# A decoder with a two-way scan on eight cores: all rows of C spread by DMA, and spare jobs one or two steps later

**Trace summary.** The page is one execution under the profiler, slowest core; times in us unless marked ns, Lnnn a source line. Parts: engine busy times, 40 slices in busy tenths (PEclk is TensorE's granted clock), DMA queues, the critical chain, the costliest instruction groups (busy, mean ns, idle before and its releaser), DMA issues.

```text
span 204.7 us, 3539 instructions; the slowest of 8 cores (204.1 to 204.7 us)
## 1 busy us (share of the span) xinstructions
PE 185.6 (91%) x1307; PEld 143.1 (70%) x1307; DVE 149.8 (73%) x238; ACT 135.1 (66%) x326; POOL 107.1 (52%) x114
## 2 busy tenths in 40 slices
PE   7677898999897999999999999999879999969994
PEld 5455666897787788898988786676555578446573
DVE  3279459999989799999999547963796455585522
ACT  3383699994799999999979323354487234484171
POOL 1500049999999969999999941400233020062020
PEclk9999999999999999999999999999999999999999
DMA  5380499999350004000000000000000000000001
GB/s 119 73 258 18 58 241 322 355 347 305 138 131 0 2 3 120 35 0 3 0 0 3 0 0 0 5 0 0 0 3 0 2 3 0 0 0 0 3 0 51
DMA packets 2802, 13.30 MB, mean 65 GB/s; under 512 B 330, under 2 KB 994, under 8 KB 2530
## 3 DMA queue, kind: packets, MB, share of 16 engines
q1 hardware_dynamic: 2786, 13.09, 22.0%
HBM read 12.80 MB, written 0.29 MB: 64 GB/s over the span
## 4 chain that ended last, share of the span: by engine, by line
PE 39%; POOL 21%; DVE 13%; ACT 13%; issue 9%; DMA 3%; SPq 0%; DVEq 0%; POOLq 0%; ACTq 0%
POOL ro_region L439 13%; POOL inject L427 6%; DMA inproj_sb<-inproj_dram 3%; ACT soft_region L634 3%; PE ps L1219 3%; PE ps L993 2%; PE ps L974 2%; DVE xc_region L1452 2%; PE ps L864 2%; PE ps L1294 2%; ACT delta_region L690 2%; PE ps L1341 2%; PE ps L1077 2%; DVE x_sb L1589 2%; PE ps L860 2%
## 5 line engine op out<-in xcount | busy, mean ns | idle before, releaser
L439 POOL TENSOR_TENSOR ro_region<-state,b_region 128x1024 f32<-128x1024 f32 x20 | 47.5, 2394 | 0.7 <-DVE state L1496 0.4
L634 ACT ACTIVATE soft_region<-delta_region,a_neg 128x255 f32<-128x255 f32 x96 | 40.7, 520 | 0.0
L1496 DVE TENSOR_TENSOR_SCAN state<-soft_region,ps 128x1024 f32<-128x1024 f32 x16 | 36.0, 2273 | 2.3 <-ACT soft_region L634 1.5
L974 PE MATMUL ps<-head_sb,inject 128*128 128x128 f32 x256 | 33.9, 275 | 1.5 <-DVE state L1496 1.1
L993 PE MATMUL ps<-head_sb,ro_region 128*128 128x128 f32 x256 | 33.5, 274 | 0.2 <-POOL ro_region L439 0.2
L974 PEld LDWEIGHTS ps<-head_sb,inject 128*128 128x128 f32 x256 | 28.7, 141 | 6.2 <-issue 3.8
L993 PEld LDWEIGHTS ps<-head_sb,ro_region 128*128 128x128 f32 x256 | 28.5, 141 | 3.2 <-issue 2.0
L427 POOL TENSOR_SCALAR inject<-inproj_sb,bt 128x512 f32<-128x512 f32 x34 | 23.3, 707 | 0.1
L481 POOL TENSOR_TENSOR x_sb<-x_sb,rows 128x512 f32<-128x512 f32 x4 | 5.2, 1294 | 33.3 <-DVE ro_region L1571 19.2
L1496 DVE TENSOR_TENSOR_SCAN state<-b_region,ps 128x1024 f32<-128x1024 f32 (+1 forms) x9 | 18.3, 2038 | 0.8 <-PE ps L974 0.7
L565 ACT ACTIVATE inject<-inproj_sb,bt 128x512 f32<-128x512 f32 x28 | 18.9, 736 | 0.0
(11 more groups left out here) (279 smaller groups left out, 349.5 us busy)
## 6 DMA issues: line engine op xcount, KB each, us to landing
layers_sb<-layers_dram SPq DMA_DIRECT2D x1, 4072.0 KB, 30.4
context_sb<-context_dram SPq DMA_DIRECT2D x1, 2517.0 KB, 19.0
b_region<-c_scratch SPq DMA_DIRECT2D x2, 768.0 KB, 8.0
inproj_sb<-inproj_dram SPq DMA_DIRECT2D x2, 512.0 KB, 6.8
b_region<-c_scratch SPq DMA_DIRECT2D x2, 512.0 KB, 6.3
proj_sb<-proj_dram SPq DMA_DIRECT2D x2, 256.0 KB, 4.3
b_region<-c_scratch SPq DMA_DIRECT2D x2, 256.0 KB, 4.6
rows<-rows_dram SPq DMA_DIRECT2D x1, 512.0 KB, 30.2
```

The lines of the kernel that those rows point to most:

```text
L439: pool.tensor_tensor(chunks(readout[:, step % RO, :]), chunks(state[step % HBUF]), c_rows[:, n:n + 1, :].broadcast_to([P, CH, SEQ]), ALU.m ...
L634: last = act.activation(chunks(decay[step % DBUF])[:, c, lo:hi], chunks(delta[d])[:, c, lo:hi], ACT.Exp, scale=a_neg[:, d, at:at + 1])
L974: last = pe.transpose(INJECT[step % 2][:, c * SEQ + t * P:c * SEQ + (t + 1) * P], inject[:, step % INJ, t * DIN + c * P:t * DIN + (c + 1) ...
L1496: dve.tensor_tensor_scan(state[step % HBUF][:, lo:hi][:, way], decay[step % DBUF][:, lo:hi][:, way], INJECT[step % 2][:, lo:hi][:, way], 0 ...
```

**Timings so far.**

| | before |
|---|---|
| median of three runs | 208.07 us |
| profiled execution, its own time | 206.82 us |
| its span, slowest of 8 cores | 204.7 us |
| busy: TensorE / Vector / ScalarE / GpSimd | 185.6 / 149.8 / 135.1 / 107.1 us |
| granted TensorE clock, all cores | 0.999 to 1.000 |
| HBM read / written | 12.80 / 0.29 MB |

**Task.**

```python
dA = jnp.exp(jnp.einsum('bdl,dn->lbdn', delta, A))
dBu = jnp.einsum('bdl,bnl,bdl->lbdn', delta, Bm, x)
Ct = jnp.transpose(Cm, (2, 0, 1))
def step(h, inp):
    dA_l, dBu_l, C_l = inp
    h = dA_l * h + dBu_l
    return (h, jnp.einsum('bdn,bn->bd', h, C_l))
_, ys = jax.lax.scan(step, h0, (dA, dBu, Ct))
```

**Patch.** All 16 rows of C of each direction go to DRAM and come back spread over the partitions by DMA; the Vector engine's four stand in a new SBUF tile, `c_rows_dve`, which takes the place of the PSUM row as second operand of its readouts. Their load is the second of the first direction's four and the last of the second direction's. TensorE no longer spreads any row. The tile v1 moves into the region of the states, which is free by then. The spare jobs from qb on move one or two steps later.

```diff
--- before.py
+++ after.py
@@ -42,7 +42,7 @@
 
 ACT_STEPS = ((3, 5, 7, 9, 11, 13, 15), (2, 4, 6, 8, 10, 12, 14))
 NPOOL = NSTATE - len(DVE_STEPS[0])
-C_GROUPS = ((0, 2), (2, 6), (6, NPOOL))
+C_GROUPS = ((0, 2), (NPOOL, NSTATE), (2, 6), (6, NPOOL))
 INJ, HBUF, RO, DBUF = 3, 4, 3, 4
 LAG = 3
 D_STEPS = (2, 3, 5, 7)
@@ -149,12 +149,12 @@
 
 
 SEMAPHORES = """x_in head_in in_x_in in_z_in proj_in_0 proj_in_1 context_in layers_in rows_in mask_in
-    c_rows_0 c_rows_1 c_rows_2 c_stored out_stored b1_split b1_turned b1_saved
+    c_rows_0 c_rows_1 c_rows_2 c_rows_3 c_stored out_stored b1_split b1_turned b1_saved
     consts pads diag_ready a_exped a_ready
     m_moments m_var m_rstd m_normed m_turned norm_t_saved
     inproj_mm z_mm z_saved conv_first conv_step conv_sum xc_ready xproj_mm xdbl_saved
     bt_mm bt_saved du_turned du_t_saved dt_mm delta_ready du_ready strip
-    decay_ready inject_pool inject_act injected scanned c_mm read_dve read_pool y_summed
+    decay_ready inject_pool inject_act injected scanned read_dve read_pool y_summed
     spare_mm spare_saved gate_ready gated gated_turned gated_act gated_dve k1c_mm k1c_saved v1c_saved k1c_turned k1c_t_saved outproj_mm
     c_moments c_var c_rstd c_shifted c_normed gq_scaled c_ss c_ms c_rms k1c_normed
     stats moments var rstd normed turned turned_act turned_dve
@@ -213,6 +213,8 @@
 
         state = [state_region[:, k * W:(k + 1) * W] for k in range(HBUF - 1)] + [soft_region[:, 2 * W:3 * W]]
         decay = [b_region[:, 3 * W:4 * W], *(soft_region[:, k * W:(k + 1) * W] for k in (0, 1, 4))]
+        after_states = carve(state_region, (("v1", (P, 4, DM)),))
+        c_rows_dve = sb("c_rows_dve", [P, NSTATE - NPOOL, SEQ])
         ro_region = sb("ro_region", [P, RO * W])
         readout = ro_region[:, :].rearrange("p (k n) -> p k n", k=RO)
         gate = sb("gate", [P, W])
@@ -280,7 +282,7 @@
         rinv = sb("rinv_sb", [P, T, NH])
         heads_01 = sb("heads_01", [P, 2])
         ckvn = sb("ckvn", [P, T, LAT])
-        v1 = sb("v1", [P, 4, DM])
+        v1 = after_states["v1"]
         k_ss = sb("k_ss_sb", [P, 4 * T])
         ms = sb("ms_sb", [P, 2, 4 * T])
         rms = sb("rms_sb", [P, 2, 4 * T])
@@ -322,7 +324,7 @@
 
         H_BANKS = [[BK[0], BK[1]], [BK[6], BK[7]]]
 
-        c_dram = nc.dram_tensor("c_scratch", [2, NPOOL, SEQ], F32, kind="Internal").ap()
+        c_dram = nc.dram_tensor("c_scratch", [2, NSTATE, SEQ], F32, kind="Internal").ap()
         c_in = [s[f"c_rows_{g}"] for g in range(len(C_GROUPS))]
 
         def col(name, c=0, n=P):
@@ -342,8 +344,8 @@
 
 
 
-        SPARE_JOBS = (("du_0", (4,)), ("du_1", (6,)), ("qb", (8,)), ("c_turn", (10,)), ("k0", (12, 12, 13, 14)),
-                      ("v0", (16, 16, 17, 18)), ("gq", (20, 20, 21, 22)), ("kb", (24, 24)), ("vo", (26, 26, 27, 28)))
+        SPARE_JOBS = (("du_0", (4,)), ("du_1", (6,)), ("qb", (9,)), ("c_turn", (11,)), ("k0", (14, 14, 15, 16)),
+                      ("v0", (18, 18, 19, 20)), ("gq", (22, 22, 23, 24)), ("kb", (26, 26)), ("vo", (28, 28, 28, 28)))
         JOBS = [*(name for name, _ in SPARE_JOBS), "ternary"]
         FILLED = {step: (name, steps) for name, steps in SPARE_JOBS for step in steps}
         EMPTIED = {min(steps[-1] + DBUF, STEPS - 1): name for name, steps in SPARE_JOBS}
@@ -367,14 +369,18 @@
             for d in range(2):
 
                 sp.wait_ge(s["xdbl_saved"], d + 1)
-                sp.dma_start(c_dram[d], xdbl[RANK + NSTATE:RANK + NSTATE + NPOOL, d, :]).then_inc(s["c_stored"], 16)
+                sp.dma_start(c_dram[d], xdbl[RANK + NSTATE:RANK + 2 * NSTATE, d, :]).then_inc(s["c_stored"], 16)
                 sp.wait_ge(s["c_stored"], 16 * (d + 1))
-                for g, (lo, hi) in enumerate(C_GROUPS):
+                for g, (lo, hi) in enumerate(C_GROUPS) if d == 0 else sorted(enumerate(C_GROUPS), key=lambda e: e[1][0]):
                     src = c_dram[d:d + 1, lo:hi, :].partition_broadcast(P).rearrange("p a n l -> p (a n) l")
-                    if d:
-
-                        sp.wait_ge(s["read_pool"], hi)
-                    sp.dma_start(c_rows[:, lo:hi, :], src).then_inc(c_in[g], 16)
+                    if lo == NPOOL:
+                        if d:
+                            sp.wait_ge(s["read_dve"], NSTATE - NPOOL)
+                        sp.dma_start(c_rows_dve[:, :, :], src).then_inc(c_in[g], 16)
+                    else:
+                        if d:
+                            sp.wait_ge(s["read_pool"], hi)
+                        sp.dma_start(c_rows[:, lo:hi, :], src).then_inc(c_in[g], 16)
                 if d == 0:
                     sp.dma_start(region["context"][:, :], dram["context"]).then_inc(s["context_in"], 16)
                     sp.dma_start(region["layers"][:, :], dram["layers"]).then_inc(s["layers_in"], 16)
@@ -953,15 +959,6 @@
                     last.then_inc(s["spare_mm"], 1)
 
 
-            def c_row(step):
-
-                k = made_before(step, True)
-                if k:
-                    pe.wait_ge(s["read_dve"], k)
-                at = RANK + NSTATE + state_of(step)
-                pe.matmul(CB[:, 0:SEQ], ident[RANK:RANK + 2 * NSTATE, at:at + 1].broadcast_to([2 * NSTATE, P]),
-                          xdbl[RANK:RANK + 2 * NSTATE, step // NSTATE, :], start=True, stop=True).then_inc(s["c_mm"], 1)
-
             def du_turn(d, h, bank):
                 for t in range(T):
                     for i in range(2):
@@ -1039,8 +1036,6 @@
                     keep_warm(12, CB)
                 if step + 1 < STEPS:
                     inject_step(step + 1)
-                if by_vector(step):
-                    c_row(step)
                 if step == 2:
                     y_begins()
                     pe.wait_ge(s["diag_ready"], 2)
@@ -1515,11 +1510,12 @@
 
             def read_out(step):
                 dve.wait_ge(s["scanned"], counted(step))
-                dve.wait_ge(s["c_mm"], made_before(step + 1, True))
+                dve.wait_ge(c_in[1], 16 * (step // NSTATE + 1))
                 if step >= RO:
                     dve.wait_ge(s["y_summed"], step - RO + 1)
+                n = state_of(step) - NPOOL
                 dve.tensor_tensor(chunks(readout[:, step % RO, :]), chunks(state[step % HBUF]),
-                                  CB[:, 0:SEQ].unsqueeze(1).broadcast_to([P, CH, SEQ]), ALU.mult).then_inc(s["read_dve"], 1)
+                                  c_rows_dve[:, n:n + 1, :].broadcast_to([P, CH, SEQ]), ALU.mult).then_inc(s["read_dve"], 1)
 
             for step in range(STEPS):
                 scan(step)
@@ -1546,12 +1542,11 @@
                                              op1=ALU.mult).then_inc(s["c_shifted"], 1)
 
             dve.wait_ge(s["scanned"], counted(STEPS - 1))
-            dve.wait_ge(s["c_mm"], made_before(STEPS, True))
             dve.wait_ge(s["y_summed"], STEPS - RO)
             for t in range(T):
                 k = STEPS - 1
                 dve.tensor_tensor(chunks(readout[:, k % RO, :])[:, :, t * P:(t + 1) * P], chunks(state[k % HBUF])[:, :, t * P:(t + 1) * P],
-                                  CB[:, t * P:(t + 1) * P].unsqueeze(1).broadcast_to([P, CH, P]), ALU.mult).then_inc(s["read_dve"], 1)
+                                  c_rows_dve[:, state_of(k) - NPOOL:state_of(k) - NPOOL + 1, t * P:(t + 1) * P].broadcast_to([P, CH, P]), ALU.mult).then_inc(s["read_dve"], 1)
 
             dve.wait_ge(s["gate_ready"], 2)
             for t in range(T):
```

**Predicted.** The prediction took the scan stage, about 30 to 116 us with Vector engine, GpSimd and TensorE nearly full, as the bound. It summed 208.1 + 8.5 + 1.0 - 1.5 = 216.1 and predicted 216.0 us, 8 in 10 within 210.0 to 221.0.

**Effect.** The edit cost 3.2% of the run time.

The changed kernel takes 214.66 us (median of four runs, 213.94 to 215.79) against 207.91 us before: a ratio of 1.0319, 95% interval 1.0284 to 1.0354. Medians are of all executions; the ratios leave out those in the chip's slower state, here the one of 215.79 us. The profiled execution took 213.94 us, its slowest core spans 211.8 us.

What follows compares the result with a forecast made beforehand.

Steps and rivals of the forecast that it cites:

- the operand: Vector engine's eight scan-stage readouts: two SBUF operands instead of one and PSUM, counted as 8.5 us lost, the main term.
- The reading of one small row: Scan stage: c_shift on two columns took 0.81 us, ending with GpSimd's product; read as the two engines taking turns.
- two terms of 9.6 us each: Eight readouts: GpSimd's cost and the Vector engine's wait, 9.6 us on either, partly the same time; counted as 8.5.
- The wait of the Vector engine: At each of eight readouts, the Vector engine waits about half a 2.4 us GpSimd product: 9.6 us.
- The hold on GpSimd: In the scan stage, each of eight readouts costs the nearly gapless GpSimd about its 1.2 us: 9.6 us.
- the products of TensorE that fall away and the later spare jobs: Scan stage: eight C-spreading products removed, about 5 us of TensorE, and waits for the turned context relieved: 1.5 us won.
- the context's later arrival: 512 KB by DMA ahead of the context brings it 1.5 us later; the Vector engine waits about 1 us.
- the turned context: Later spare jobs should remove TensorE's 1.32 us wait for it and part of the Vector engine's 1.4 us wait.
- The wait for the context: Vector engine waits about 1 us, as the context, wanted at 41.14, lands 1.5 us later than near 41.
- The sum: Whole kernel: 208.1 + 8.5 + 1.0 - 1.5 = 216.1 us.
- the relief: TensorE freed of eight products and spare jobs moved later: 1.5 us won.

**Why the prediction was right in direction and size, and which of its terms were off.**

**The main cause.** The change made the kernel 3.2% slower, 214.66 us against 207.91, because the Vector engine's eight readouts take both operands from SBUF. Such an instruction and GpSimd's instructions, which read SBUF almost without a gap in the scan stage, do not run side by side. With the second operand put back into PSUM and all else of the change kept (the rows stale, not spread anew), the kernel took 206.31 us: the operand costs 8.35 us, more than the whole loss.

**The reading of one small row was the key.** The prediction took from the trace of before that a two-column operation with two SBUF operands had lasted 0.81 us and ended with GpSimd's product, and read it as the two engines taking turns. That is what the trace after shows for the wide readouts: one that started at 98.16 ended at 100.16, 1.08 us after GpSimd's product had ended at 99.08. The two-column operation itself, which now comes right behind a readout that has waited, took 0.15 us on every core. Eight small two-column multiplications with both operands in SBUF, added to the kernel before, lasted up to 3.59 us each and brought it to 214.23 us; the same eight with one operand in PSUM lasted 0.13 us and left it at 207.29 us. So neither the width nor an added instruction is the cause, but the second SBUF operand. The Trainium skill, "SBUF — State Buffer", section "Who interferes with whom", says that a Vector instruction with two SBUF inputs contends with a GpSimd instruction that reads SBUF; these runs agree.

**The size was near partly by luck.** For the operand 8.5 us was predicted, and 8.35 was measured (7.9 if each kernel is compared with the one before as measured beside it). But the 8.5 was not worked out: two terms of 9.6 us each, "partly the same time", were put at less than either, and both terms were too large. The wait of the Vector engine was to be half a 2.4 us product for each readout, 9.6 us in all; on a typical core (core 2) the eight readouts took 18.0 us instead of 9.7, so 8.3 us, of which 3.1 us lie in the two halves of the last one. The hold on GpSimd was to be 1.2 us a readout, 9.6 us; its injected products took 29.9 us on that core against 23.4 before, so 6.5 us: seven readouts each held the instruction behind them by some 1.0 us. On this core that was always an injected product; on core 5 one of GpSimd's own readouts was held and took 3.35 us.

**How much is wait and how much hold is not settled.** The small multiplications wait but hold GpSimd for almost nothing. They cost 6.5 us of the time (214.23 against 207.71 of the kernel before on the same chip), but 4.3 us on the median core (the median span of all cores, 208.7 against 204.4), while the SBUF operand cost 7.7 us on the median core (210.3 against 202.6). By these numbers the wait is more than half of the loss. The rest can't be read off exactly: these multiplications wait at other moments than the readouts, 4.3 to 7.7 us a core beyond their own work against 8.3, and that kernel lacks the other parts of the change.

**What was won.** The prediction counted 1.5 us for the products of TensorE that fall away and the later spare jobs, and 1.0 us lost by the context's later arrival, 0.5 us in favour. With the operand in PSUM the kernel was 1.4 us faster than the one before of the same chip (206.31 against 207.71; by the interval of the ratio, 0.5 to 1.9 us), so 0.5 is at the lower end of what was measured. With the eight products back as well it took 206.93 us, a ratio of 0.9984 (0.9950 to 1.0018). The 1.3 us for which TensorE stood waiting for the turned context are gone, as predicted, but TensorE now waits 1.05 us ahead of another spare job, at about 65 us. The runs don't split the spare jobs from the DMA.

**The wait for the context was over-sized.** The step that failed is that 512 KB more ahead of it would bring the context 1.5 us later. From issue to landing it took 18.5 us before and 18.8 after (medians of the eight cores), and in the profiled execution after seven cores do not wait for it and one waits 0.2 us. In the two kernels with the PSUM operand seven of sixteen cores waited, 0.2 to 0.7 us but for one of 1.6; that one had issued the transfer at 23.61 us, against 21.84 at the latest before, so the added bytes are not what made it wait so long. Why they delayed the context by so little is open.

**The sum** gave 216.1 us, 1.4 us too high: 0.9 by the relief and the context together (0.5 counted, 1.4 measured), 0.4 by the kernel before (208.1 against the 207.71 beside which the 1.4 was measured), and the rest by the operand.

**What a relieved engine was worth.** TensorE's idle time behind the Vector engine's scans went from 1.1 us to 7.1 to 9.9 us a core. Not all of that is the price of the operand: with the operand back in PSUM it was still 4.2 to 5.9 us a core, in a kernel that is faster than the one before. Some 3 us of it is work taken from an engine that then waits for the scans. The rest is the delay of the Vector engine, which runs on to TensorE (it may not turn the next product into PSUM before the scan of two steps earlier has read its own), ScalarE and GpSimd, since a step of the scan needs all four engines within rings of three or four buffers.

**What to carry to other kernels.**

Before an operand of the Vector engine moves from PSUM to SBUF, count the SBUF operands of the instruction that results, and look at what GpSimd does at that moment: where both engines are nearly full, freeing TensorE at that price loses. To find such a conflict in a trace, look for a tiny instruction that lasts far too long and ends with one of GpSimd's; the wait is inside its duration, not in the idle time before it. Its cost can be measured with instructions of two columns that wait but hold nothing, beside a control with one operand in PSUM.

**What the hardware showed that was not expected.**

**The waiting engine does not always get in at the next boundary.** On the slowest core one readout lasted 6.11 us:

```profile
86.52 2.38 POOL L445 TENSOR_TENSOR ro_region<-state,b_region 128x1024 f32<-128x1024 f32 x1
...
87.52 6.11 DVE L1517 TENSOR_TENSOR ro_region<-soft_region,c_rows_dve 128x1024 f32<-128x1024 f32 x1
...
88.87 1.36 POOL L433 TENSOR_SCALAR inject<-inproj_sb,bt 128x512 f32<-128x512 f32 x2
...
90.20 2.35 POOL L445 TENSOR_TENSOR ro_region<-state,b_region 128x1024 f32<-128x1024 f32 x1
```

GpSimd's product, its two injected products and another product went by, with no gap; only when that ended at 92.55 and GpSimd itself had to wait for a scan did the readout run, until 93.63. Why it got in at the next boundary elsewhere and not here, the runs don't show. On the other seven cores no whole readout of the second direction lasts over 2.44 us; core 7 has one of 4.11 us in the first direction, and a span of 211.7 us. So the same program has cores of 209.3 to 211.8 us, and the slowest one is the time. In three of the four executions of the changed kernel the cores lie 2.5 to 4.1 us apart (6.0 in the other), with the small multiplications 4.6 to 6.1, and in 22 of 23 of the kernel before 2.0 in the median and 3.2 at most.

**A second loss followed on TensorE.** It idled 4.89 us for that scan, and then its granted clock was lower: columns are the stretch, its length, busy us by engine (instructions), and the granted clock behind GpSimd's.

```profile
95.98 1.70 PE L971 MATMUL ps<-head_sb,inject 128*128 128x128 f32 x8 [4.89 <-DVE state L1491]
```

```profile
95.00:97.00 2.00, 1.02 (x6) 1.05 (x7) 2.00 (x2) 1.13 (x3) 1.09 (x1) 0.81 0.00 0
97.00:99.00 2.00, 2.00 (x12) 2.00 (x11) 2.00 (x2) 1.85 (x5) 2.00 (x3) 0.50 0.00 0
99.00:101.00 2.00, 2.00 (x13) 1.78 (x12) 1.19 (x1) 2.00 (x7) 2.00 (x2) 0.84 0.00 0
```

At 0.50, which is 1.2 GHz, eight products that take 1.04 to 1.09 us elsewhere took 1.70. They lie on the chain of work that ended last. Core 7, too, was at 0.50 (from 82 to 86 us) after its readout of 4.11 us.

**One small operation with a single SBUF input waited too.** Scaling two columns from SBUF to SBUF by a constant took 0.13 to 0.15 us before, at the boundary between two of GpSimd's products; after the change it fell inside one, took 0.51 to 0.81 us and ended within 0.04 us of it on all eight cores (on core 2, 44.33 against 44.31). The rows are core 5 before, then core 2 after:

```profile
43.99 0.14 DVE L1542 TENSOR_SCALAR g_sc<-context_sb 128x2 f32<-128x2 f32 x1
44.03 2.37 POOL L439 TENSOR_TENSOR ro_region<-state,b_region 128x1024 f32<-128x1024 f32 x1
```

```profile
41.96 2.35 POOL L445 TENSOR_TENSOR ro_region<-soft_region,b_region 128x1024 f32<-128x1024 f32 x1
...
43.54 0.79 DVE L1538 TENSOR_SCALAR g_sc<-context_sb 128x2 f32<-128x2 f32 x1
```

The Trainium skill, "SBUF — State Buffer", section "Who interferes with whom", says that tensor_scalar can enter a mode that takes both ports, and can then contend with GpSimd, when its operands meet certain conditions. The rows agree with that; that the operation was in such a mode, no row shows. The scans, with one SBUF and one PSUM input, stay at 2.27 us beside any of GpSimd's instructions.
